# A two-layer cross-attention kernel with a new prologue: split weights, warm-up matmuls, bias sums on VectorE

**Profiler page.** The page is one execution under the profiler, slowest core; times in us unless marked ns, Lnnn a source line. Parts: engine busy times, 40 slices in busy tenths (PEclk is TensorE's granted clock), DMA queues, the critical chain, the costliest instruction groups (busy, mean ns, idle before and its releaser), DMA issues.

```text
span 1207.9 us, 25274 instructions
## 1 busy us (share of the span) xinstructions
PE 1159.0 (96%) x7985; PEld 1078.0 (89%) x7985; DVE 883.6 (73%) x2061; ACT 858.5 (71%) x1736; POOL 968.5 (80%) x772
## 2 busy tenths in 40 slices
PE   6969999999999999999999999999999999999983
PEld 5659999999999999999999999999999999999873
DVE  0346787778777777777787778777877787777763
ACT  1436777777777777777777777777777777777752
POOL 1335888898889888988898889888888988898764
PEclk8989999999999999999999999999999999999997
DMA  8235666676667666766666666666666666676431
GB/s 347 68 117 187 227 212 219 216 238 204 223 210 238 201 224 216 231 203 226 218 224 206 228 221 220 212 226 226 212 218 215 237 207 223 209 243 201 155 123 53
DMA packets 131839, 250.09 MB, mean 207 GB/s; under 512 B 15712, under 2 KB 89440, under 8 KB 123232
## 3 DMA queue, kind: packets, MB, share of 16 engines
q1 hardware_dynamic: 130800, 248.64, 61.6%
q10 hardware_dynamic: 1008, 1.06, 0.2%
HBM read 165.68 MB, written 83.95 MB: 207 GB/s over the span
## 4 chain that ended last, share of the span: by engine, by line
PE 93%; DMA 2%; DVE 1%; ACT 1%; POOL 1%; issue 1%; ACTq 0%; POOLq 0%; DVEq 0%
PE bank L314 90%; PE bank L392 2%; DMA beta_b<-in_beta 1%; PE bank L429 1%; PE bank L423 1%; ACT bank L502 0%; DVE scol L826 0%; DVE stats L847 0%; PE bank L442 0%; DMA gT<-g_dram 0%; POOL PT_lo L954 0%; POOL Y L1010 0%; POOL yT_lo L954 0%; DVE R L839 0%; ACTq L507 0%
## 5 line engine op out<-in xcount | busy, mean ns | idle before, releaser
L954 POOL TENSOR_TENSOR xT_lo<-IN,xT_hi 128x1024 fp32r<-128x1024 f32 x64 | 154.3, 2411 | 27.9 <-ACT xT_hi L502 27.9
L954 POOL TENSOR_TENSOR yT_lo<-yT_raw,yT_hi 128x1024 fp32r<-128x1024 f32 x64 | 152.4, 2381 | 28.0 <-ACT yT_hi L502 26.6
L1010 POOL TENSOR_TENSOR Y<-Y,gamma_b 128x512 f32<-128x512 f32 x128 | 162.9, 1295 | 0.9 <-ACT Y L636 0.9
L1013 POOL TENSOR_TENSOR Y<-Y,beta_b 128x512 f32<-128x512 f32 x128 | 163.1, 1298 | 0.0
L636 ACT ACTIVATE Y<-R,nmr,rstd 128x512 f32<-128x512 f32 x128 | 97.5, 809 | 80.8 <-POOL nmr L1002 80.8
L1000 POOL TENSOR_TENSOR rstd<-ve,half 128x2 f32<-128x2 f32 x64 | 44.8, 700 | 133.1 <-DVE nmu L862 133.1
L314 PE MATMUL bank<-yT_hi,A_hi 128*128 128x256 f32 x512 | 145.5, 284 | 5.3 <-POOL yT_lo L954 5.3
L314 PE MATMUL bank<-xT_hi,A_hi 128*128 128x256 f32 x512 | 145.5, 284 | 0.0
L314 PE MATMUL bank<-xT_hi,A_lo 128*128 128x256 f32 x512 | 145.3, 284 | 0.0
L314 PE MATMUL bank<-yT_lo,A_hi 128*128 128x256 f32 x512 | 145.2, 284 | 0.0
L314 PE MATMUL bank<-xT_lo,A_hi 128*128 128x256 f32 x512 | 145.0, 283 | 0.0
(11 more groups left out here) (108 smaller groups left out, 4252.1 us busy)
## 6 DMA issues: line engine op xcount, KB each, us to landing
IN<-in_packed SPq DMA_DIRECT2D x64, 1024.0 KB, 4.9
R<-in_x SPq DMA_DIRECT2D x64, 512.0 KB, 4.4
y_dram<-y_blk SPq DMA_DIRECT2D x256, 128.0 KB, 2.6
yT_raw<-y_dram SPq DMA_DIRECT2D x64, 512.0 KB, 3.7
out<-Y SPq DMA_DIRECT2D x64, 512.0 KB, 2.6
E_dram<-E_blk SPq DMA_DIRECT2D x256, 64.0 KB, 1.8
PT_raw<-E_dram SPq DMA_DIRECT2D x64, 256.0 KB, 2.8
gT<-g_dram SPq DMA_DIRECT2D x64, 128.0 KB, 3.7
```

The costliest lines, as they stand in the source:

```text
L954: return nc.gpsimd.tensor_tensor(dst, src, fp(hi), ALU.subtract)
L1010: nc.gpsimd.tensor_tensor(y[:, q, :], y[:, q, :], gamma_b[:, :], ALU.mult).then_inc(Y_mul, 1)
L1013: last = nc.gpsimd.tensor_tensor(y[:, q, :], y[:, q, :], beta_b[:, :], ALU.add)
```

**Timings so far.**

- median of three runs: 1209.86 us
- profiled execution: 1209.69 us
- its span in the profile: 1207.9 us
- TensorE matmuls: 1159.0 us busy, 96%
- one 128x256 matmul `xT_hi` with `A_hi`, mean of 512: 284 ns
- VectorE: 883.6 us, 73%
- ScalarE: 858.5 us, 71%
- GpSimd: 968.5 us, 80%
- chain of waits that ended last: TensorE 93%, DMA 2%

**Task.**

```python
# layer 0
Q = query @ Wq + bq;  K = key @ Wk + bk;  V = key @ Wv + bv
weights = softmax(Q @ K.T * 512 ** -0.5, axis=-1)
x = query + (weights @ V) @ Wo + bo
# layer 1, softmax over the queries
q = x @ Wq + bq;  k = latent @ Wk + bk;  v = latent @ Wv + bv
w = softmax(q @ k.T * 512 ** -0.5, axis=1)
x = w @ v + x
out = (x - mean(x)) * rsqrt(var(x) + 1e-6) * gamma + beta
```

**Change tried.** The prologue is written anew; the loop keeps its order of calls.

- `Wq` and `Wk` of layer 0 are loaded in halves over h. One semaphore (`wa0_in`) counts the halves h = 0, 1, another (`wb0_in`) the halves h = 2, 3, and `A0_product` works on the first while the second is on its way. Each other weight and bias has its own semaphore, and the order of the loads changes.
- TensorE first does 32 matmuls of `ones` with `ones` (`warm_up`), whose result is not used.
- The bias terms were 16, 8 and 8 matmuls over h. Now VectorE sums the scaled weight rows over h (`over_h`, four instructions each), and TensorE sums the result over the partitions with `ones`: two matmuls of one column for `c0`, one matmul of 512 columns for `c1_b` and one for `g1_b`. A matmul that gave the seeded bank its first start is gone.
- The calls on each engine stand in a new order, and `Z0` and `gcol` have two buffers in place of one.

```diff
-        gcol = sb("gcol", [P, ST, 32])
+        gcol = [sb(f"gcol{n}", [P, ST, 32]) for n in range(2)]
...
+        Z0 = [sb(f"Z0{n}", [P, ST]) for n in range(2)]
...
+        c0_part = PT_raw[:, :, :, :].rearrange("p a b c -> p (a b c)")[:, 0:L]
+        c1_part = y_blk[:, :, :, :].rearrange("p a b c -> p (a b c)")[:, 0:D]
+        g1_part = y_blk[:, :, :, :].rearrange("p a b c -> p (a b c)")[:, D:2 * D]
...
-            weights(WqT0_s, WqT0, 0)
-            weights(WkT0_s, WkT0, 1)
+            weights(WkT0_s, WkT0, wa0_in, slice(0, 2))
+            weights(WqT0_s, WqT0, wb0_in, slice(2, 4))
+            weights(WqT0_s, WqT0, wa0_in, slice(0, 2))
+            weights(WkT0_s, WkT0, wb0_in, slice(2, 4))
             load_IN(Seq(0))
-            weights(WvT0_s, WvT0, 2)
-            weights(Wo0_s, Wo0, 3)
+            weights(Wo0_s, Wo0, wo0_in)
+            weights(WkT1_s, WkT1, wk1_in)
+            weights(WvT0_s, WvT0, wv0_in)
             load_IN(Seq(1))
-            weights(WqT1_s, WqT1, 4)
-            weights(WkT1_s, WkT1, 5)
             load_x(Seq(0))
-            weights(Wv1_s, Wv1, 6)
             load_x(Seq(1))
+            weights(WqT1_s, WqT1, wq1_in)
             load_IN(Seq(2))
             write_E0(Seq(0))
             read_E0(Seq(0))
+            weights(Wv1_s, Wv1, wv1_in)
...
+            write_y(Seq(1))
             read_g(Seq(0))
-            write_y(Seq(1))
...
+            def A_part(dst, WqT, WkT, n, hs):
                 for k in (0, 1):
                     d = 2 * n + k
-                    for h in range(HT):
-                        last = nc.tensor.matmul(dst[:, k * L:(k + 1) * L], WqT[:, h, d * P:(d + 1) * P],
-                                                WkT[:, h, :], start=(h == 0), stop=(h == HT - 1))
-                last.then_inc(su_full, 1)
-
-            def over_h(dst, stat, mov):
+                    for h in hs:
+                        last = nc.tensor.matmul(dst[:, k * L:(k + 1) * L], WqT[:, h, d * P:(d + 1) * P], WkT[:, h, :],
+                                                start=(k == 0 and h == 0), stop=(h == HT - 1), skip_group_check=True)
+                return last
...
+            def warm_up():
+                pe.wait_ge(ones_set, 1)
+                for _ in range(32):
+                    nc.tensor.matmul(bank[0][:, 0:P], ones[:, :], ones[:, :], start=True, stop=True)
+
+            def A0_product():
+                pe.wait_ge(wa0_in, 32)
+                for n in range(2):
+                    A_part(bank[6 + n], WqT0_s, WkT0_s, n, (0, 1))
+                pe.wait_ge(wb0_in, 32)
+                for n in range(2):
+                    A_part(bank[6 + n], WqT0_s, WkT0_s, n, (2, 3)).then_inc(A0_full, 1)
...
-                    last = nc.tensor.matmul(dst, stat(h), mov[:, h, :], start=(h == 0), stop=(h == HT - 1))
-                last.then_inc(su_full, 1)
-
-            def wide(n):
-                return lambda h: bcol[:, n, h:h + 1].to_broadcast([P, P])
-
-            pe.wait_ge(w_in[0], 16)
-            pe.wait_ge(w_in[1], 16)
-            A_half(bank[6], WqT0_s, WkT0_s, 0)
-            A_half(bank[7], WqT0_s, WkT0_s, 1)
-            pe.wait_ge(b_in, 16 * 7)
-            for l in range(LT):
-                for h in range(HT):
-                    last = nc.tensor.matmul(bank[4][:, l:l + 1], WkT0_s[:, h, l * P:(l + 1) * P],
-                                            bcol[:, 0, h:h + 1], start=(h == 0), stop=(h == HT - 1))
-            last.then_inc(su_full, 1)
-            pe.wait_ge(su_lo, 2)
-            u_(Seq(0))
-            pe.wait_ge(w_in[2], 16)
-            pe.wait_ge(w_in[3], 16)
-            over_h(bank[6][:, :], lambda h: WvT0_s[:, h, 0:P], Wo0_s)
-            over_h(bank[7][:, :], lambda h: WvT0_s[:, h, P:2 * P], Wo0_s)
...
+            def c0_product():
+                pe.wait_ge(c0_sum, 1)
+                for l in range(LT):
+                    last = nc.tensor.matmul(bank[4][:, l:l + 1], c0_part[:, l * P:(l + 1) * P], fp(ones[:, 0:1]),
+                                            start=True, stop=True)
+                last.then_inc(c0_full, 1)
+
+            def c1_product():
+                pe.wait_ge(c1_sum, 1)
+                nc.tensor.matmul(bank[0][:, :], fp(ones[:, :]), c1_part[:, :], start=True, stop=True).then_inc(c1_full, 1)
+
+            def g1_product():
+                pe.wait_ge(g1_sum, 1)
+                pe.wait_ge(A1_lo, 2)
+                nc.tensor.matmul(g1_b[:, :], fp(ones[:, :]), g1_part[:, :], start=True, stop=True).then_inc(g1_full, 1)
...
+            warm_up()
+            A0_product()
+            c0_product()
+            u_first()
+            Bv_product(0)
+            Bv_product(1)
             S0_(Seq(0))
             u_(Seq(1))
-            over_h(bank[0][:, :], wide(1), Wo0_s)
-            pe.wait_ge(w_in[4], 16)
-            pe.wait_ge(w_in[5], 16)
-            A_half(bank[5], WqT1_s, WkT1_s, 0)
+            c1_product()
+            A1_product(0)
             S0_(Seq(1))
-            over_h(bank[3][:, :], wide(2), WqT1_s)
+            A1_product(1)
             Pc_(Seq(0))
             u_(Seq(2))
-            out_(Seq(0), 0)
-            out_(Seq(0), 1)
-            pe.wait_ge(su_lo, 6)
-            A_half(bank[0], WqT1_s, WkT1_s, 1)
+            out_first()
+            g1_product()
+            S0_(Seq(2))
+            u_(Seq(3))
             Pc_(Seq(1))
-            S0_(Seq(2))
             out_(Seq(1), 0)
             out_(Seq(1), 1)
-            u_(Seq(3))
-
-            pe.wait_ge(su_lo, 7)
-            pe.wait_ge(ones_set, 2)
-            nc.tensor.matmul(S1_bank[:, :], ones[:, :], Bv[0][:, 0, :], start=True, stop=True).then_inc(su_full, 1)
-            v_(Seq(0))
+            v_first()
+            pe.wait_ge(V1_lo, 1)
...
-            for n, v in enumerate((bq0, bv0, bk1)):
-                act.dma_start(bcol[:, n, :], v.rearrange("(p t) -> p t", p=P)).then_inc(b_in, 16)
+            for n, (v, landed) in enumerate(((bq0, bq0_in), (bv0, bv0_in), (bk1, bk1_in))):
+                act.dma_start(bcol[:, n, :], v.rearrange("(p t) -> p t", p=P)).then_inc(landed, 16)
             for dst, v in ((c1_b, bo0), (bv1_b, bv1), (gamma_b, gamma), (beta_b, beta)):
-                act.dma_start(dst[:, :], v.rearrange("(a n) -> a n", a=1).to_broadcast([P, D])).then_inc(b_in, 16)
+                act.dma_start(dst[:, :], v.rearrange("(a n) -> a n", a=1).to_broadcast([P, D])).then_inc(rows_in, 16)
...
             xT_h(Seq(0))
             cT_h(Seq(0))
-            half_hi(A0[0], 0, bank[6], 1)
-            half_hi(A0[0], 1, bank[7], 2)
+            A0_h(0)
+            A0_h(1)
+            u_h_first()
             C_h(Seq(0))
-            act.wait_ge(su_lo, 3)
-            u_h(Seq(0))
+            Bv_h(0)
             xT_h(Seq(1))
-            Bv_hi(0, bank[6], 4)
-            Bv_hi(1, bank[7], 5)
+            C_h(Seq(1))
+            Bv_h(1)
+            exps0(Seq(0))
             cT_h(Seq(1))
-            exps0(Seq(0))
-            C_h(Seq(1))
             u_h(Seq(1))
+            out_seed_first()
+            cT_h(Seq(2))
             xT_h(Seq(2))
-            act.wait_ge(su_lo, 6)
-            out_seed_(Seq(0))
-            half_hi(A1[0], 0, bank[5], 7)
+            PT_h(Seq(0))
+            A1_h(0)
             exps0(Seq(1))
-            act.wait_ge(w_in[6], 16)
-            copy(flat(V1[0]), flat(Wv1_s)).then_inc(su_hi, 1)
-            PT_h(Seq(0))
-            cT_h(Seq(2))
+            A1_h(1)
+            V1_h()
+            Pc_h(Seq(0))
             C_h(Seq(2))
-            Pc_h(Seq(0))
             u_h(Seq(2))
             xT_h(Seq(3))
+            cT_h(Seq(3))
+            exps0(Seq(2))
             PT_h(Seq(1))
-            cT_h(Seq(3))
-            half_hi(A1[0], 1, bank[0], 9)
             out_seed_(Seq(1))
-            Pc_h(Seq(1))
-            exps0(Seq(2))
             C_h(Seq(3))
             u_h(Seq(3))
+            Pc_h(Seq(1))
             yT_h(Seq(0))
             out_seed_(Seq(2))
-            act.wait_ge(su_full, 10)
-            S1_seed_(Seq(0))
             PT_h(Seq(2))
             v_h(Seq(0))
+            S1_seed_first()
...
+            def over_h(part, W, n, step, done):
+                nc.vector.tensor_scalar(part, W[:, 0, :], bcol[:, n, 0:1], None, ALU.mult).then_inc(sum_step, 1)
+                for h in range(1, HT):
+                    dve.wait_ge(sum_step, step + h)
+                    last = nc.vector.scalar_tensor_tensor(part, W[:, h, :], bcol[:, n, h:h + 1], part, ALU.mult, ALU.add)
+                    last.then_inc(sum_step if h < HT - 1 else done, 1)
+
+            def c0_parts():
+                dve.wait_ge(bq0_in, 16)
+                dve.wait_ge(wa0_in, 32)
+                dve.wait_ge(wb0_in, 32)
+                over_h(c0_part[:, :], WkT0_s, 0, 0, c0_sum)
...
+            c0_parts()
+            A0_l(0)
+            c0_()
+            A0_l(1)
+            c1_parts()
             u_l(Seq(0))
-            Bv_lo(0, bank[6], 3)
-            Bv_lo(1, bank[7], 4)
```

(189 more changed lines are left out.)

**Predicted.** TensorE was taken to set the pace, with only the ramp able to move the end. Savings of 9.4 + 3 + 3 + 4 + 2.7 + 4.6, about 27 us, less 6, left about 21: 1189 us, range 1181 to 1199.

**Outcome.** Run time went down by 1.7%.

The kernel after took 1190.02 us (median of four runs, 1188.57 to 1191.45) beside 1209.92 us before: a ratio of 0.9828, 95% interval 0.9814 to 0.9843, which is 1.7% faster (the two medians alone divide to 0.9836). The profiled execution took 1189.45 us and has a span of 1187.7 us, 20.2 us less than before.

The account below looks back on a forecast made before the run.

Parts of the forecast that it names:

- Order of calls: Ramp: `v` of sequence 0 (waited 4.07 us) saves 3 us, the later 5.8 us wait for `PT_lo` of sequence 2 saves 4.
- Bias sums on VectorE: Ramp: three bias products shrink to one or two matmuls each, an estimated 0.45 us apiece, saving about 9.4 us.
- Waiting for all bias rows: First bias product in the ramp: a semaphore of its own cuts its 4.32 us wait to perhaps 1 us, saving 3.
- Warm-up, 2.7 us: First product of the ramp: warmed up, its 32 matmuls take 7.2 us in place of 9.96, saving 2.7.
- Slow stretches after waits, 4.6 us: `u` and `v` of sequence 0 in the ramp: at full speed, two groups of 24 matmuls give back 2.3 us each.
- Set aside, 6 us: Ramp: round trips through memory come into view with less work to hide them; 6 us of the saving given back.

**Why the prediction was right in its total, and which steps were off.**

The forecast was 1189 us, and 1190.02 us was measured. The main cause is as it was put: TensorE never rests in the steady loop, so only the ramp, the prologue ahead of it, counts, and the ramp lost TensorE work and waits. The first matmul of `s` of sequence 0, with which the ramp is over, starts at 82.9 in place of 103.8 us, and 1104 to 1105 us follow it in both kernels. Ahead of it TensorE's idle time fell from 23.1 to 8.9 us. Of the forecast's terms the warm-up was wrong, the bias sums were sized too high, and one wait was removed in the main by something else than was said; the 6 us that were set aside for round trips through memory covered this, so that the total came within about 1 us is partly luck.

- **Order of calls: right, and the largest part.** It was said that `v` of sequence 0 waited 4.07 us and `Pc` of sequence 2 another 5.8 us because their operands stood behind calls on ScalarE that had to wait for something else, and that the new order frees them, for 7 us. After, these waits are 1.12 and 1.50 us, with 1.85 us more for the `S1` that follows. Putting the old order back from `out` of sequence 0 on, and nothing else, brought waits of 4.34 and 7.11 us and 1200.90 us, 10.0 us above the kernel after.
- **Bias sums on VectorE: right, but sized too high at 9.4 us.** With all three sums put back on TensorE the kernel took 1197.34 us, 6.4 us above the kernel after. Two errors are in the size. Each float32 call leaves two rows (18 warm-up calls left 36), so the new single calls of 512 columns took about 0.9 us and not 0.45. And the 3.58 us of the first bias product in the kernel before were 16 rows at a granted clock of 0.50; at 1.00 they took 1.84 us.
- **Waiting for all bias rows: right in size (4.32 us ahead of the first bias product became 1.07 us behind it, at `u`), wrong in its reason.** The forecast was that this product waited for a row that it does not use, and gave the 3 us saved to a semaphore of its own alone. With the wait for all rows put back the kernel took 1192.70 us, 1.8 us above the kernel after, with intervals that overlap, and the product waited 1.57 us; put back together with the bias sums and the old order it did not wait at all. The last row landed 17.7 us after its issue before, and 13.4 to 15.3 us after it in the seven kernels with the new loads (their order, and the weights in halves), so the loads did most of it; they were not changed alone. The row is issued from ScalarE's queue and the loads that moved from SyncE's. The Trainium skill, "DMA: Bandwidth & Descriptors", section "Issuing engines are not separate DMA queues", says that transfers of all issuing engines run on the same 16 DMA engines and interleave; that the row's landing moved with the other queue's loads agrees with it.
- **Warm-up, 2.7 us: wrong.** The forecast was that the first product of weights, `A0`, would take 7.2 in place of 9.96 us behind the 32 float32r warm-up matmuls. It took 9.90 us after 7.09 us of warm-up, 9.96 us before the change, and 8.72 us with the warm-up taken out, when the kernel took 1190.01 us; behind the same warm-up it took 9.06 to 9.67 us in four more kernels. The step that failed is this 7.2 us. It took for granted that any matmuls raise the clock. The product itself is in float32; with float32 warm-up matmuls of the same 128 columns in place of the float32r ones it did take 7.17 us and the kernel 1187.75 us, which points to the clock as the cause of its slow part, and to float32r matmuls that had not raised it; the recorded granted clock, 1.00 in all of these stretches, does not confirm it. The Trainium skill, "TensorE: Matmul & The Clock Gate", section "What's actually happening", has it that "the default state is throttled, and activity releases the throttle"; the float32 run agrees, and in the float32r run the pace behind 7.09 us of matmuls was still the low one.
- **Slow stretches after waits, 4.6 us: right.** `u` of sequence 0 went from 0.41 to 0.28 us a matmul and `v` likewise, about 2.2 and 2.4 us for 24 matmuls. The granted clock had been 0.50, 1.2 GHz, behind the waits of 4.32, 4.07 and 5.8 us. In the kernel after it is 1.00, 2.4 GHz, from 17 us on, in all but a short stretch of the ramp behind the last two waits (1.50 and 1.85 us), where it is 0.50 again.
- **Set aside, 6 us: right in kind, too much in size.** It was for round trips through memory that come into view. New waits of 0.86 and 1.41 us came at `Pc` and `out` of sequence 1 and 1.85 us at `S1`, where ScalarE had waited 3.65 us for `g` to come back from device memory; a wait of 1.21 us at `Pc` of sequence 0 is gone, so some 3 us came in all. The rest of the 6 us paid for the warm-up and the bias sums.

With the bias sums, the wait and the order put back together the kernel took 1205.80 us, 16.3 us above the kernel after. That leaves 4.5 us to the 1210.28 us of the kernel before. For most of it the rows point to the loads, by which the first bias product started at 17.50 us and at a granted clock of 1.00, against 21.74 us and 0.50, and `u` at 20.27 us, against 25.17; the old loads alone were not tried. The halves of `Wq` and `Wk` did not let the first product start earlier: it started at 8.07 us, at 8.26 us without the warm-up, and at 7.46 us before.

**What to carry to other kernels.**

In a kernel with a loop bound by one engine, add up that engine's idle time and slow time ahead of the loop, and trace each wait back to the call that stands in front of the awaited one on its own engine: a reordering of calls there was worth more here than the work that was moved to VectorE (10.0 against 6.4 us). Take the price of an instruction from a stretch at the same clock, and look up how many rows one call leaves. A warm-up has done its work only if the first real product behind it is faster; read that row, not the warm-up's own.

**What the runs showed of the hardware that was not expected.**

The records of the granted clock do not show the slow start. TensorE in one stretch of the kernel after, behind the last waits of the ramp (us, busy and count, granted clock, DMA share, GB/s):

```profile
72.00:73.00 1.00, 1.00 (x7) 0.50 0.94 373
```

The first product of the same run, by its line (us, matmuls busy and count, weight loads busy and count, clock, DMA share, GB/s; a matmul that reaches into a stretch is counted in it):

```profile
11.00:12.00 1.00, 1.00 (x4) 0.81 (x3) 1.00 0.98 383
...
16.00:17.00 1.00, 1.00 (x7) 0.87 (x6) 1.00 1.06 426
```

At 72 us the drop stands in the record as 0.50. At 11 us the record says 1.00, while the same instruction runs at little more than half the pace that it has at 16 us, and a warm-up with float32 matmuls in place of float32r takes that slow stretch away. The Trainium skill, "TensorE: Matmul & The Clock Gate", section "Seeing it yourself", warns that such clock events are not always reliable; these rows agree, and the pace of one instruction form is the better witness.

Float32r matmuls of 128 columns on one and the same operand took 0.22 us each (7.09 us for 32), and the product behind them began at the slow pace; 36 rows of float32 of the same shape took 5.79 us, 0.16 us each, with the pace rising from 7 to 11 in a microsecond on the way, and the product behind them ran at the fast pace from its start.
